# Layer norm statistics from the transposed pieces of x, and one run of row sums per attention unit

**Trace summary.** The page is one execution under the profiler, slowest core; times in us unless marked ns, Lnnn a source line. Parts: engine busy times, 40 slices in busy tenths (PEclk is TensorE's granted clock), DMA queues, the critical chain, the costliest instruction groups (busy, mean ns, idle before and its releaser), DMA issues.

```text
span 3119.3 us, 38185 instructions; the slowest of 8 cores (3083.4 to 3119.3 us)
## 1 busy us (share of the span) xinstructions
PE 2708.8 (87%) x12306; PEld 1160.8 (37%) x12554; DVE 1430.7 (46%) x2061; ACT 1314.4 (42%) x1346; POOL 127.0 (4%) x243
## 2 busy tenths in 40 slices
PE   2567667667888999999999999999999999999998
PEld 1223223223343333333333333344444444444443
DVE  1445544445455777777777777665000000000003
ACT  0212212212347988988989888743000000000002
POOL 0000000000000000000000000000000000000000
PEclk8788888789999999999999999999999999999999
DMA  8466676575530000110100100044433333338444
GB/s 157 123 152 138 142 159 148 130 162 130 99 78 13 8 4 11 19 24 18 28 18 18 19 14 4 15 148 120 81 72 73 72 68 68 68 68 158 73 73 176
DMA packets 86464, 245.49 MB, mean 79 GB/s; under 512 B 10792, under 2 KB 14888, under 8 KB 82032
## 3 DMA queue, kind: packets, MB, share of 16 engines
q0 software_dynamic: 34272, 125.47, 23.3%
q1 hardware_dynamic: 52000, 117.57, 13.0%
HBM read 347.41 MB, written 21.04 MB: 118 GB/s over the span
## 4 chain that ended last, share of the span: by engine, by line
PE 57%; DMA 14%; ACT 11%; DVE 9%; issue 8%; SPq 1%; DVEq 0%; ACTq 0%; another core or an unknown queue 0%
DMA xs<-x_my 11%; PE ops L1181 9%; PE gup L1145 9%; ACT P L834 9%; PE gup L1131 9%; PE S L1009 7%; PE yps L1024 6%; DVE accs L616 3%; PE accp L939 3%; PE wop L1065 3%; PE accp L979 3%; DMA mbe<-statd 2%; DVE bn L493 2%; PE accp L957 1%; PE yps L1037 1%
## 5 line engine op out<-in xcount | busy, mean ns | idle before, releaser
L834 ACT ACTIVATE P<-S 128x1536 bf16<-128x1536 f32 (+1 forms) x704 | 936.6, 1433 | 115.2 <-PE S L1009 64.1
L616 DVE TENSOR_TENSOR accs<-accs,P 128x1536 f16<-128x1536 f16 (+1 forms) x576 | 532.0, 924 | 167.8 <-ACT P L834 141.8
L1009 PE MATMUL S<-qth,KT_sb 128*128 128x512 bf16 x2003 | 548.0, 378 | 16.9 <-ACT P L834 5.8
L1024 PE MATMUL yps<-P,V_sb 128*128 128x512 bf16 x2007 | 549.2, 379 | 2.4
L939 PE MATMUL accp<-xt,wk 128*128 128x512 bf16 x971 | 277.3, 439 | 162.8 <-DVE V_sb L572 114.8
L737 DVE TENSOR_TENSOR hid<-sg,gup 128x512 bf16<-128x512 bf16 x86 | 58.9, 687 | 571.1 <-PE gup L1149 571.1
L1131 PE MATMUL gup<-xn2T,wg 128*128 128x512 bf16 x1348 | 309.4, 379 | 2.8 <-DVE hid L737 1.3
L1145 PE MATMUL gup<-xn2T,wu 128*128 128x512 bf16 x1343 | 307.5, 380 | 1.3
L1181 PE MATMUL ops<-wdc,hid 128*128 128x512 bf16 x1348 | 300.9, 379 | 1.5
L881 ACT ACTIVATE sg<-gup 128x512 bf16<-128x512 f32 x86 | 51.3, 597 | 581.1 <-PE gup L1138 581.1
L493 DVE BATCH_NORM_STATS2 bn<-xs 128x6 f32<-128x512 f32 x256 | 174.0, 688 | 251.6 <-DMA xs<-x_my 251.4
(11 more groups left out here) (136 smaller groups left out, 1782.2 us busy)
## 6 DMA issues: line engine op xcount, KB each, us to landing
xs<-x_my SPq DMA_DIRECT2D x256, 256.0 KB, 4.9
xt<-xT POOLq DMA_DIRECT2D x62, 512.0 KB, 10.0
wg<-wg_r POOLq DMA_DIRECT2D x43, 512.0 KB, 6.1
wu<-wu_r POOLq DMA_DIRECT2D x43, 512.0 KB, 8.1
wdc<-wd_r POOLq DMA_DIRECT2D x40, 512.0 KB, 5.1
mbe<-statd SPq DMA_DIRECT2D x16, 512.0 KB, 3.6
wq<-wq_h POOLq DMA_DIRECT2D x16, 512.0 KB, 5.6
wo<-woT POOLq DMA_DIRECT2D x16, 512.0 KB, 5.1
```

Source lines behind the costliest of these rows:

```text
L616: v.tensor_tensor(a[:, 0:w], a[:, 0:w], P_sb[n % NP][:, 0:w], ALU.add).then_inc(add_done, 1)
L834: a.activation(P_sb[n % NP][:, 0:w], S_ps[n % 2][:, 0:w], AF.Exp, scale=SCALE, bias=SHIFT).then_inc(e_done, 1)
L1009: mm = te.matmul(S_ps[n % 2][:, j * 512:(j + 1) * 512], KT_sb[:, kvh * NT + kt * 128:kvh * NT + (kt + 1) * 128], qth[h % 2][:, qb * 512:(q ...
L1024: mm = te.matmul(yps[u % 2][:, :], V_sb[:, kvh * NT + kt * 128:kvh * NT + (kt + 1) * 128], P_sb[n % NP][:, j * 512:(j + 1) * 512], start=( ...
```

**Timings so far.**

| what | value |
|---|---|
| time, median of 3 runs | 3132.21 us (3117.27 to 3132.24) |
| profiled execution, its time | 3121.16 us |
| span of its slowest core | 3119.3 us |
| busy: TensorE, VectorE, ScalarE | 2708.8, 1430.7, 1314.4 us |
| 400 to 500 us (keys, values): TensorE, VectorE, ScalarE busy | 71.70, 47.09, 20.40 us of 100 |
| granted TensorE clock there, DMA share | 0.86, 0.70 |
| 800 to 900 us (queries): TensorE busy, clock | 91.52 us of 100, 1.00 |
| 1200 to 1400 us (attention): TensorE, VectorE, ScalarE busy | 183.59, 147.92, 177.18 us of 200 |
| granted clock there, DMA share | 1.00, 0.11 |
| mean of one exponential (L834, 128x1536 and some 128x1024) | 1433 ns |
| mean of one f16 add (L616, the same sizes) | 924 ns |

**Computes.**

```python
xn = (x - mean(x)) / sqrt(var(x) + 1e-5)            # x: 8192 x 2048, D = 2048
q, k, v = xn @ Wq.T, xn @ Wk.T, xn @ Wv.T           # 16 query heads, 4 key/value heads of 128
q, k = rms_norm(q), rms_norm(k)                     # over a head's 128
y = softmax(q @ k.T * 128**-0.5) @ v                # all 8192 keys, no mask
vn = v / norm(v);  y = y - sum(y * vn) * vn         # per head, with the query token's own v
x = x + layernorm(y @ Wo.T)
x = x + layernorm(ffn(layernorm(x)))                # gated, 5504 wide, with low-rank experts
```

**Modification.** The token-major read, the statistics in DRAM and their spreading go. VectorE adds the transposed pieces (x in f16) and ScalarE's squares of them (bf16), folds each to 512 columns, and TensorE multiplies by ones: that gives sums and sums of squares spread over the partitions and, in eight one-column products, per token. The core's own two blocks are centred in place before the queries, so the column sums of the query weights go. In attention a unit has one run of adds (three row sums in place of six), the dots and row sums come later, and there are six buffers of exponentials in place of five.

```diff
-        def stat_piece(b, k):
-            v.bn_stats(bn6[t % 2][:, c * 6:(c + 1) * 6], xs[n % 4][:, :]).then_inc(sx_done, 1)
...
+        def x_add(b, hh):
+                v.wait_ge(xt_in[p % 6], 16 * (p // 6 + 1))
...
+                v.tensor_tensor(s, s, half_block(b, hh), ALU.add).then_inc(sx_done, 1)
+        def q_add(b, hh):
+            v.wait_ge(xq_done, 8 * b + hh + 1)
...
+                v.tensor_tensor(s, s, xsq_at(b, hh % 2), ALU.add).then_inc(sq_sum, 1)
+        def fold(b):
+            v.tensor_tensor(s[:, 0, :], s[:, 0, :], s[:, 1, :], ALU.add).then_inc(sx_done, 1)
...
+        def spread(b):
+            v.wait_ge(mb_done, b + 1)
+            e = mbe[b % 2][:, 512:1024]
+            v.scalar_tensor_tensor(e, ssp[0][:, :], RMS_EPS / D, e, ALU.mult, ALU.subtract).then_inc(me_done, 1)
+            v.wait_ge(sv_done, b + 1)
+            step(v.tensor_scalar(m[:, :], ssp[1][:, 0:8], 1.0 / D, None, ALU.mult))
...
+        def own_centre(s, k):
+            v.tensor_tensor(four(t[:, :]), four(t[:, :]), mbh[:, :].unsqueeze(1).to_broadcast([128, 4, 512]),
+                            ALU.subtract).then_inc(xc_done, 1)
...
             hat(4 * b + 3)
-            if more and b >= 1:
-                for k in range(8, 16):
-                    stat_piece(b + 1, k)
+            if more:
+                q_add(b + 1, 3)
+                for hh in range(4, 8, 2):
+                    x_add(b + 1, hh)
+                    x_add(b + 1, hh + 1)
+                    q_add(b + 1, hh)
+                    q_add(b + 1, hh + 1)
+                fold(b + 1)
             for t in range(4):
+                values_out(b, t)
+            if b + 1 < NBLK:
+                spread(b + 1)
...
+        def x_square(b, hh):
+            a.activation(xsq_at(b, hh % 2), half_block(b, hh), AF.Square).then_inc(xq_done, 1)
+        def x_mean(b):
+            a.wait_ge(sm_done, b + 1)
+            a.activation(mbe[b % 2][:, 0:512], misc[:, :], AF.Copy, scale=1.0 / D)
+            a.activation(mbe[b % 2][:, 512:1024], misc[:, :], AF.Square, scale=RMS_EPS ** 0.5 / D).then_inc(mb_done, 1)
...
+        def x_sums(b):
+            te.wait_ge(sx_done, 8 * (b + 1))
+            te.matmul(misc[:, :], onesh[:, :], s1, start=True, stop=True)
+            te.wait_ge(sq_sum, 8 * (b + 1))
+            te.matmul(ssp[0][:, :], onesb[:, :], s2, start=True, stop=True).then_inc(sm_done, 1)
+            for t in range(4):
+                te.matmul(ssp[1][:, t:t + 1], s1[:, tokens(t)], onesh[:, 0:1], start=True, stop=True)
+                mm = te.matmul(ssp[1][:, 4 + t:5 + t], s2[:, tokens(t)], onesb[:, 0:1], start=True, stop=True)
+            mm.then_inc(sv_done, 1)
...
+                    if cb == 13 and (b == 1 and j == 1 or b >= 2 and j == 0):
+                        x_sums(b)
...
-            if half == 0:
-                if 2 <= h <= NMY + 1:
-                    te.wait_ge(vnT_done, h - 1)
-                col_sum(wq_sb[h % 6], NKV + h)
...
-NP = 5
+NP = 6
...
-            for r in (2 * k, 2 * k + 1):
-                mm = te.matmul(yps[u % 2][:, :], onesh[:, :], accs[(2 * u + r // 3) % 3][:, (r % 3) * 512:(r % 3 + 1) * 512],
-                               start=(r == 0), stop=(r == 5))
+            mm = te.matmul(yps[u % 2][:, :], onesh[:, :], accs[u % 2][:, k * 512:(k + 1) * 512],
+                           start=(k == 0), stop=(k == 2))
...
-                if g == 5:
+                if g == 7:
                     dots(u - 1)
-                if 8 <= g <= 10:
-                    row_sums(u - 1, g - 8)
+                if 12 <= g <= 14:
+                    row_sums(u - 1, g - 12)
```

More of the change, by code:

```diff
@@ L35 @@
 NG = len(GS)
-HALF = NG // 2
 NTOT = NU * NG
-NP = 5
+NP = 6
 NCH = 11
+QJ = [(0, 0), (1, 0), (2, 0), (0, 1), (1, 1), (2, 1)] + [(h, s) for h in range(3, 16) for s in range(2)]
 RMS_EPS = float(np.finfo(np.float32).eps)
@@ L42 @@
 SCALE = HD ** -0.5
-SHIFT = -3.0
+SHIFT = -5.0
 CONST = 8320
@@ L140, in small @@
         return t
-    eye_sb = small("eye_sb", [128, 128], BF16, 256)
-    onesb = small("onesb", [128, 128], BF16, 256)
+    eye_sb = at("eye_sb", [128, 128], BF16, VR + 65536)
+    onesb = at("onesb", [128, 128], BF16, VR + 65536 + 256)
     onesh = small("onesh", [128, 128], F16, 256)
-    negS = small("negS", [128, 20], F32, 80)
-    bn6 = [small(f"bn6_{i}", [128, 24], F32, 96) for i in range(2)]
+    negS = small("negS", [128, 4], F32, 16)
     mv = [small(f"mv{i}", [128, 8], F32, 32) for i in range(2)]
-    me = small("me", [128, 32], F32, 128)
-    meT = [small(f"meT{i}", [128, 32], F32, 128) for i in range(2)]
+    msq = small("msq", [128, 4], F32, 16)
+    mbh = small("mbh", [128, 512], F16, 1024)
     rr = [small(f"rr{i}", [128, 4], F32, 16) for i in range(2)]
@@ L165, in build @@
     vnst = at("vnst", [128, 512], BF16, VNST)
-    xs = [at(f"xs{i}", [128, 512], F32, XS + 2048 * i) for i in range(4)]
+    sx = at("sx", [128, 1024], F16, XS)
+    sq = at("sq", [128, 1024], BF16, XS + 2048)
+    xsq = [at(f"xsq{i}", [128, 1024], BF16, XS + 4096 + 2048 * i) for i in range(2)]
     xt = [at(f"xt{i}", [128, 2048], BF16, XT + 4096 * i) for i in range(6)]
@@ L181, in build @@
     qth = [at("qth0", [128, TPC], BF16, SVB), at("qth1", [128, TPC], BF16, VTMP)]
-    accs = [at(f"accs{i}", [128, 1536], F16, ACCB + 3072 * i) for i in range(3)]
-    P_sb = [at(f"P{i}", [128, 1536], BF16, PB + 3072 * i) for i in range(NP)]
+    accs = [at(f"accs{i}", [128, 1536], F16, ACCB + 3072 * i) for i in range(2)]
+    P_sb = [at(f"P{i}", [128, 1536], BF16, PB + 3072 * i if i < 5 else ACCB + 6144) for i in range(NP)]
     yT = [at(f"yT{k}", [128, 4 * TPC], BF16, o) for k, o in enumerate([WK, WK + 8192, WK + 16384, YT3])]
@@ L264, in build @@
     xt_free = sem("xt_free")
-    xs_in = [sem(f"xs_in{i}") for i in range(4)]
-    sx_done, me_done, rs_done, nm_done = sem("sx_done"), sem("me_done"), sem("rs_done"), sem("nm_done")
-    me_out, mb_in = sem("me_out"), [sem("mb_in0"), sem("mb_in1")]
+    sx_done, sq_sum, xq_done = sem("sx_done"), sem("sq_sum"), sem("xq_done")
+    sm_done, sv_done, mb_done, me_done = sem("sm_done"), sem("sv_done"), sem("mb_done"), sem("me_done")
+    var_done, rs_done, nm_done = sem("var_done"), sem("rs_done"), sem("nm_done")
     sk_done, ns_done = sem("sk_done"), sem("ns_done")
+    mbh_done, xc_done, qc_done = sem("mbh_done"), sem("xc_done"), sem("qc_done")
     svp_done, svb_done = sem("svp_done"), sem("svb_done")
@@ L316, in adds, with two, key_rest, half_block @@
         u, g = divmod(n, NG)
[L317 to L322, removed]
+        return u * (NG - 1) + (max(g - 1, 1) if g else 0)
+    def two(ap):
+        return ap.rearrange("p (k d) -> p k d", k=2)
+    def key_rest(t, j):
+        return t[:, :].rearrange("p (k q) -> p k q", k=NKV)[:, j:j + 2, NT - 512:NT]
+    def half_block(b, hh):
+        p = 4 * b + hh // 2
+        t = xt[p % 6] if p < 62 else xtq[p - 62]
+        return two(t[:, (hh % 2) * 1024:(hh % 2 + 1) * 1024])
+    def sx_at(b):
+        return two(sx[:, :]) if b < NBLK - 1 else key_rest(KT_sb, 0).bitcast(F16)
+    def sq_at(b):
+        return two(sq[:, :]) if b < NBLK - 1 else key_rest(KT_sb, 2)
+    def xsq_at(b, i):
+        return two(xsq[i][:, :]) if b < NBLK - 1 else key_rest(V_sb, 2 * i)
     def tokens(t):
@@ L329, in sync @@
         s.dma_start(out=ebias_sb[:, :], in_=ebias).then_inc(c_in, 16)
[L331 to L359, removed]
         def head(h):
-            s.wait_ge(q_st[0], 16 * (h + 1))
-            s.wait_ge(q_st[1], 16 * (h + 1))
+            for part in range(2):
+                q = QJ.index((h, part))
+                s.wait_ge(q_st[q % 2], 16 * (q // 2 + 1))
             s.dma_start(out=qth[h % 2][:, :], in_=qtd[h, :, :]).then_inc(qth_in[h % 2], 16)
         for q in range(NQJ):
-            h, half = divmod(q, 2)
-            if q == 24:
+            h, half = QJ[q]
+            if q == 26:
                 s.wait_ge(ve_done, 4 * NBLK)
@@ L373, in sync @@
             s.wait_ge(kh_done, NKJ + q + 1)
-            s.dma_start(out=qtd[h, :, half * 512:(half + 1) * 512], in_=qst[half][:, :]).then_inc(q_st[half], 16)
+            s.dma_start(out=qtd[h, :, half * 512:(half + 1) * 512], in_=qst[q % 2][:, :]).then_inc(q_st[q % 2], 16)
         for h in range(2, NH):
@@ L509, in centre @@
-        def centre(i):
[L510 to L515, removed]
+        def x_add(b, hh):
+            p = 4 * b + hh // 2
+            if p < 62:
+                v.wait_ge(xt_in[p % 6], 16 * (p // 6 + 1))
+            else:
+                v.wait_ge(xtq_in[p - 62], 16)
+            s = sx_at(b)
+            if hh == 1:
+                if b >= 1:
+                    v.wait_ge(sv_done, b)
+                v.tensor_tensor(s, half_block(b, 0), half_block(b, 1), ALU.add).then_inc(sx_done, 1)
+            else:
+                v.wait_ge(sx_done, 8 * b + hh - 1)
+                v.tensor_tensor(s, s, half_block(b, hh), ALU.add).then_inc(sx_done, 1)
@@ new lines, in q_add @@
+        def q_add(b, hh):
```

(188 more changed lines are left out.)

105 lines of the change are left out of this document (54 added, 51 removed).

**After the run.** New time over old: 0.8915, so faster.

The changed kernel takes 2787.71 us (median; 3132.22 us before): ratio 0.8915, 95% interval 0.8884 to 0.8946. A run of either program in which one die ran at a lower clock is left out of the ratio.

What follows compares the result with a forecast made beforehand. The prediction took value evictions behind statistics waiting for the token-major read, and ScalarE's waits in attention, as the bounds: 3132 - 185 (blocks) - 40 (start) - 15 (queries) - 80 (attention) = about 2810 us, range 2715 to 2930.

Steps and rivals of the forecast that it cites:

- The size of a block: Keys and values: 29 us of TensorE work plus 5 to 6 us idle, 35 us a block.
- The reason: Keys and values: value evictions stand behind statistics waiting for token-major pieces; removing that read saves 15 x 12.5 = 185 us.
- The start and the queries: Before the blocks and attention: start gains about 40 us without token-major pieces, queries about 15 without 256 one-column products.
- The one-column products: Queries: doing without 256 one-column products on TensorE gains about 15 us.
- Attention: Attention: later dots, three row sums and a sixth buffer remove some 70% of 106 us a millisecond of waits: 80 us.
- The sixth buffer: Attention: one more buffer of exponentials, named with later dots and three row sums for the 80 us together.
- The other side: Adds and squares hold evictions longer, 49 us a block, and the single run of adds delays ScalarE: about 3155 us; slower 0.02.

**Why the prediction was right.**

The kernel went from 3132 to 2788 us; 2810 was forecast, with a range that holds it. The main cause is the stage of keys and values: 180.1 of the 333.3 us of span, 47.5 to 35.5 us a block in the mean. Two chains through DMA that stopped TensorE in every block are gone: the token-major read, whose removal alone in the kernel before gave 39.5 us a block and 2984 us, and the trip of the statistics through DRAM, whose removal besides gave 32.3 us a block and 2871 us.

**The size of a block was right.** It was taken as 29 us of work at full clock and 5 to 6 us of idle, 35 us; measured 35.5 in the mean of all 15 intervals, 34.9 from block 1 to block 13. The 29 us are what the run with neither read nor trip shows: 30.3 us a block at a granted clock of 1.00, 1.3 of them TensorE's waits. From 300 to 600 us TensorE's waits fell from 86.4 us to 32.5, per block from 86.4 x 47.5/300 = 13.7 to 32.5 x 35.5/300 = 3.8. The key products got faster in the mean, 435 to 394 ns, 2.6 us for a block's 64; the value products took 379 ns in both. So 9.9 + 2.6 us, less some 0.6 us for the new products with ones, make the 12 us. The 5 to 6 us over the 29 were thus not all idle: 3.8 us are waits, and the new products and key products still slower than 379 ns make up about 1.6.

**The reason was half of it.** The prediction put the whole saving on the read: evictions that stand in VectorE's order behind statistics that wait for the token-major pieces. From block 1 to block 13 a block took 46.9 us before, 38.4 with the read alone taken away, 30.3 with the trip taken away besides, and 34.9 in the changed kernel. So the read is worth 8.5 us a block and the trip 8.1, in this order; on the eight cores these are 6.7 to 8.5 and 7.1 to 8.3, and the trip was not taken away with the read left in. The step that was missing is the trip through DRAM: statistics written, read back to all partitions, and only then the first centring. With the read alone taken away it stood out, with 11.8 us from the first write to the first centring of a block and 6.27 us of idle TensorE behind it. The change's own statistics give 4.6 us back (34.9 against 30.3), since the first centring waits for sums, products with ones and the spread: in one block of the trace 4.5 us from the first product with ones (325.15 us) to the first centring (329.65 us), with TensorE idle 2.68 us. The total came out because the new block was added up from work and idle, with the wait for the spread sums in the idle, and not from a price of the read; the trip was hidden in the old block's 47.5 us.

**How the read acted.** Traffic and wait are both in it. In 20 us of a block in which both kinds of pieces were on the way the DMA engines were 93% busy and TensorE was busy for 10.5 of them. TensorE's wait behind the value evictions, 50.2 us from 200 to 500 us, was gone with the read alone taken away. With a read of the old size (208 of its 256 pieces) put back into the changed kernel, and nothing waiting for it, the transposed pieces landed in 10.5 us instead of 6.3 and the kernel took 2844.63 us, 57 more; 3.7 us for each block read. The Trainium skill ("DMA: Bandwidth & Descriptors", section "Issuing engines are not separate DMA queues") says that transfers from different engines' queues run on the same 16 DMA engines and interleave; the traces agree, with these 10.5 and 6.3 us for transfers issued by GpSimd while SyncE issues the others. How the 8.5 us divide between traffic and VectorE's wait in the old order was not measured by itself: the 3.7 us are of the new order, where the statistics too hang on the transposed pieces.

**The start and the queries.** Forecast 40 and 15 us, measured 38.7 and 21.8. The start was put on the token-major pieces alone, and there too the reason was half of it: with the read alone taken away the first value eviction came at 86.5 us instead of 105.4, 18.9 us earlier. TensorE's wait for the first centred key of block 0, in the kernel before, without the read and in the changed kernel, points to the trip for the rest, though no run took the trip away from block 0:

```profile
83.43 0.59 PE L920 MATMUL ssp<-ksq,onesb 128*128 128x512 bf16 x1 [37.27 <-ACT ksq L779]
63.36 0.58 PE L920 MATMUL ssp<-ksq,onesb 128*128 128x512 bf16 x1 [15.48 <-ACT ksq L779]
41.23 0.38 PE L1022 MATMUL ssp<-ksq,onesb 128*128 128x512 bf16 x1 [2.07 <-ACT ksq L859]
```

The queries kept their 144 us where only the statistics were changed, so the gain there comes with x centred in place: no column sums of the weights and no centring of each query. The one-column products, the only term forecast, were 8.7 us busy there; the larger part is TensorE's wait for the centred queries' squares, 13.5 us before and 0.4 after.

**Attention: right cause, sized too low.** Forecast 80 us, measured 95.2. The 80 were 70% of 106 us of ScalarE's waits a millisecond over 1.13 ms; the stretch has 1.05 ms, which gives 78. The waits between the first and last exponential went from 64.1 + 42.6 + 5.2 = 111.9 us to 9.4 + 8.0 + 1.0 = 18.4, 84% less. That scores were late because TensorE stood for VectorE at the dots and row sums was right, and it reached further than forecast: the 42.2 us that the prediction read as a wait for VectorE's adds were late scores too, and of all waits in the kernel before 80 us lie in the two groups behind these two stands. When ScalarE waited, the add that frees the exponential's buffer had ended at least 2.4 us before, and a score product 0.2 to 0.5 us before. The new places of dots, row sums and VectorE's steps carry the gain: with the old places alone put back the stretch was 1031.8 us, 75.1 us longer, with TensorE standing about 1 us at the dots and 1 us at the first row sum in each unit, and 73 of ScalarE's 97 us of waits behind these two stands. With six products and five buffers put back instead, at the new places, it was 975.9 us, 19.2 longer, and the same to 0.1 us on four other cores; the 93 further products take 20.1. The sixth buffer, which the prediction had named as a third cause, shows no effect of its own, since with five the buffers were free at least 2.8 us before each wait ended. The two runs leave 0.9 of the 95.2 us, so the single run of adds counts by the products that it saves. The later reciprocals were not tried by themselves; in the unit of the trace with the old places they come 5 us behind ScalarE's second long wait.

**The other side.** Evictions held longer by the adds and squares did not come about: VectorE's adds, at 0.69 us, wait for the late pieces behind running value products, and TensorE waited only 2.8 us in 300 for the folded sums.

**What to carry to other kernels.**

When a transfer's wait ends last in a stage, look for the next transfer in the same chain before giving the whole gap to the first: here a small one that looked like 3 us a block was worth 8 once the large one was gone. A second read of data that is already on its way in another layout cost in two ways here, in traffic that made the other loads late and in the in-order engine that waited for it. Before a wait is put down to a full buffer, compare when the step that frees the buffer ended: here it had ended 2.4 us or more before, and another operand was late. In a pipeline that is nearly full, a step that needs another engine's result belongs a few groups behind the step that makes it: moving it gained four times what halving its work did.

**What the hardware showed that was not expected.**

A wait of TensorE goes on costing after it has ended, by the clock. In the changed kernel, after the 2.68 us wait of a block, 16 key products took 5.30 us; 16 such products without a long wait before them took 3.61 us earlier in the run. In the kernel before without the read, 16 took 5.77 us after a wait of 6.27 us. The slow products' weight loads follow each other in 0.43 us, where the loads of 52 value products, 11.10 us in all, follow each other in 0.216 us: the two levels of 1.2 and 2.4 GHz; the granted clock of the blocks (200 to 500 us) was 0.85 before, 0.98 after and 1.00 with neither read nor trip. The Trainium skill ("TensorE: Matmul & The Clock Gate", section "What's actually happening") gives these two levels, by how busy TensorE was lately; the trace agrees, with 0.43 and 0.216 us for 512 columns.

A transfer of 512 KB from DRAM to all partitions, 3.6 us to landing in the kernel before, took 6.3 us in the median when the read was taken away. In the timelines it was issued at 323.93 us before, 14.5 us after the last load of a transposed piece (309.46 us), and without the read at 330.28 us, 2.7 us after the last of four (317.22 to 327.58 us): less traffic in all, and a slower transfer on the path. That the loads in flight slowed it fits these times, but was not tried by itself.
